# Pre-LN attention and a ternary FFN: the layer norm of x applied to columns that are loaded already turned

## The chip, the cores and the metric

The kernel runs on one core of a Trainium2 chip. The metric is the device time of one execution in microseconds. Before the change three executions took 1631.96, 1631.95 and 1630.19 us, median 1631.95.

## The reference

x has 4 x 2048 rows of 512. A layer norm without weights, attention with 16 heads in a window of 128 to each side, and a residual; then a second layer norm, a quantised linear layer and a residual.

```python
x = x + attn(layernorm(x))
x = x + ffn(layernorm(x))

def layernorm(x):
    return (x - mean(x)) / sqrt(var(x) + 1e-5)

def attn(x):                       # 16 heads of 32
    q, k, v = x @ wq.T + bq, x @ wk.T + bk, x @ wv.T + bv
    scores = q @ k.T * 32 ** -0.5  # allowed where |i - j| <= 128, else -inf
    return softmax(scores) @ v @ wo.T + bo

def ffn(x):
    w_scale = mean(abs(weight))
    q_weight = sign(weight) * (abs(weight) > 0.5 * w_scale)
    i_scale = max(abs(x)) / 127.0
    q_input = clip(round(x / i_scale), -128, 127)
    return q_input @ q_weight.T * w_scale * i_scale + bias
```

## The kernel before

The 8192 rows of x are 64 blocks of 128 rows. A **chunk** is 4 blocks, so there are 16 chunks, and a **step** of the main loop (`step(c, ...)`, once on each engine's own instruction list) handles the attention of one chunk and prepares the next. A step has 16 **slots**. A slot is one block of queries and one group of 4 heads. Every wait is a semaphore written by hand and each engine's list is in program order, so a late instruction holds all that stand behind it on its engine.

In a slot TensorE computes the scores of 4 heads (L1099), transposes the probabilities of the slot before (L1114), transposes `spread` (L1118; the reciprocals of the softmax sums, each repeated over the 32 columns of its head) and computes half of one projection unit before the last two heads and half behind them. `PLAN` says which unit a slot has: K, Q and V of the next blocks, or O, the output projection of a finished block, in slots 2, 6, 10 and 14. A unit is 12 matrix products, since each operand is split in a high and a low part (`_hi`, `_lo`) and three of the four products are kept. In slots 1, 5, 9 and 13 the product of the probabilities of 4 slots with v (L1133) stands ahead of the scores. VectorE takes the maximum of the scores (L857), inverts the sums (L847) and copies half of the transposed probabilities; ScalarE takes the exponentials (L648) and copies the other half. GpSimd makes `spread` first in every slot (`repeat`, L544), then the low part of the K or Q unit of the slot before (`kq_rest`, L517), then, in slots 1, 5, 9 and 13, the low part of the attention output (`low`, L536), and in slots 0, 4, 8 and 12 the residual plus bias (L508).

x goes this way. SyncE loads a chunk of rows two chunks ahead into `x_in` (L358), once the last of the 4 blocks before was transposed. In slots 8 to 11 VectorE takes mean and variance of one block each (`block_stats`, L725 and L728), in slot 12 GpSimd makes the reciprocal root (`rstd`, L469), in slots 12 to 15 VectorE normalises a block (`norm`, L732). In slots 3 to 6 of the next step TensorE transposes a block (`turn_x`, L1041), between the first two heads of the slot before and the projection; ScalarE rounds the result out of PSUM to `xt_hi` (L607) and VectorE subtracts it for `xt_lo` (L741). `xt_hi` and `xt_lo`, with the columns of x on the partitions, feed K, Q and V. The first two chunks are prepared in the **head**, ahead of the loop: chunk 0 wholly, of chunk 1 the statistics and two normalisations, while TensorE computes K and Q of chunk 0. `head_low` (L803) is the low part of such a unit; TensorE begins the loop when the last one is there. GpSimd splits the weights of o in the head, behind `rstd` of chunk 1 (L474). Behind the loop comes the FFN, block by block.

## Time and profile before

| | |
|---|---|
| median of the runs | 1631.95 us |
| the profiled execution | 1633.08 us |
| its span | 1631.3 us |
| TensorE busy | 1598.3 us, 98% |
| VectorE busy | 1230.2 us, 75% |
| ScalarE busy | 1153.8 us, 71% |
| GpSimd busy | 456.1 us, 28% |
| mean granted clock of TensorE | 0.993 |

The span is the time from the first to the last instruction of the profiled execution; its own time is 1.8 us longer. Busy is the time in which an engine had an instruction under way. PE is TensorE, PEld its loads of weights, DVE VectorE, ACT ScalarE, POOL GpSimd, SP SyncE; a "q" behind a name is the engine's sequencer. Matrix products overlap in the pipeline, so the mean duration of one (273 to 442 ns) is longer than the distance between two starts.

### The profile page before, as it was taken

To read this page: it belongs to the slowest core of one execution; us is meant where nothing else is said; L and a number is where in the kernel's file an instruction comes from. 1 tells how busy PE (TensorE), PEld (TensorE's weight loads), DVE (VectorE), ACT (ScalarE), POOL (GpSimd) and SP (SyncE) were. 2 spreads that over 40 slices of the span, in tenths; PEclk is the share of its full clock that TensorE was granted. 3 is DMA by queue.
4 is the path that set the end of the run, shared out by engine and by line. 5 is a ranking of instruction groups with operands and counts; after the bars stand their busy time and mean duration, and the time that the engine had idled before them with its cause. 6 is when DMAs were issued, how large, how long until landed. Compare 5 with 4: busy or idle time off the path is not lost.

```text
span 1631.3 us, 45281 instructions
## 1 busy us (share of the span) xinstructions
PE 1598.3 (98%) x16514; PEld 1259.9 (77%) x16514; DVE 1230.2 (75%) x3717; ACT 1153.8 (71%) x3069; POOL 456.1 (28%) x607
## 2 busy tenths in 40 slices
PE   8999999999999999999999999999999999998699
PEld 7778888787788888777787888787777888776354
DVE  6787777777777877777777777777687777677587
ACT  5676776767676776767777676767677676766487
POOL 5132322313232232323323231323323232333100
PEclk9999999999999999999999999999999999999799
DMA  5100101010100101010010101001010101000498
GB/s 175 40 27 23 45 27 49 19 53 27 53 15 28 53 25 44 28 53 15 28 52 28 43 25 53 28 16 52 27 53 17 52 27 53 15 27 28 147 387 318
DMA packets 47961, 92.83 MB, mean 57 GB/s; under 512 B 3840, under 2 KB 3840, under 8 KB 47744
## 3 DMA queue, kind: packets, MB, share of 16 engines
q1 hardware_dynamic: 47744, 89.93, 16.1%
q8 instruction: 136, 2.23, 0.6%
q14 instruction: 81, 0.66, 0.1%
HBM read 56.37 MB, written 33.55 MB: 55 GB/s over the span
## 4 chain that ended last, share of the span: by engine, by line
PE 95%; DVE 1%; ACT 1%; issue 1%; POOL 0%; POOLq 0%; DVEq 0%; ACTq 0%
PE bank L1114 21%; PE bank L1020 15%; PE bank L1022 14%; PE bank L1021 14%; PE bank L1099 11%; PE bank L1133 10%; PE bank L1223 3%; PE bank L1118 2%; PE bank L1041 2%; PE bank L1220 1%; PE bank L1213 1%; ACT queries_hi L599 0%; ACT kq L601 0%; DVE probs_t L843 0%; DVE probs L857 0%
## 5 line engine op out<-in xcount | busy, mean ns | idle before, releaser
L648 ACT ACTIVATE probs<-probs,neg_max 128x384 f32<-128x384 f32 (+1 forms) x1024 | 610.0, 599 | 10.2 <-DVE neg_max L857 8.1
L857 DVE CUSTOM_DVE_ANT_0 probs<-bank,mask 128x384 f32<-128x384 f32 (+1 forms) x1024 | 508.8, 534 | 49.1 <-PE bank L1099 38.9
L1114 PE MATMUL bank<-ident,probs 128*128 128x128 f32 x2944 | 421.2, 278 | 6.7 <-ACT probs_t L641 3.5
L1114 PEld LDWEIGHTS bank<-ident,probs 128*128 128x128 f32 x2944 | 331.8, 141 | 98.2 <-issue 52.9
L641 ACT COPY probs_t<-bank 128x384 f32<-128x384 f32 (+1 forms) x512 | 238.2, 465 | 231.7 <-PE bank L1114 221.0
L843 DVE COPY probs_t<-bank 128x384 f32<-128x384 f32 (+2 forms) x512 | 311.8, 609 | 72.4 <-PE bank L1118 70.5
L544 POOL COPY spread<-inv_sum 128x128 f32<-128x128 f32 x256 | 74.4, 291 | 942.1 <-DVE inv_sum L847 604.2
L648 ACT ACTIVATION_READ_ACCUMULATOR probs<-probs,neg_max 128x1 f32 x1024 | 194.4, 190 | 0.0
L1133 PE MATMUL bank<-probs_t,v 128*32 128x128 f32 x5888 | 175.9, 275 | 0.8 <-ACT probs_t L641 0.8
L1133 PEld LDWEIGHTS bank<-probs_t,v 128*32 128x32 f32 x5888 | 158.4, 111 | 23.6 <-issue 22.4
L865 DVE TENSOR_TENSOR att<-bank,probs_t 128x512 f32<-128x512 f32 x64 | 44.2, 691 | 157.0 <-PE bank L1133 155.2
L662 ACT CAST att_hi<-att 128x512 fp32r<-128x512 f32 x64 | 39.6, 620 | 162.5 <-DVE att L865 162.5
L1099 PEld LDWEIGHTS bank<-keys_hi,queries_hi 32*128 32x128 f32 x1152 | 53.5, 182 | 83.6 <-issue 81.2
L1020 PE MATMUL bank<-wo_hi,att_hi 128*128 128x512 f32 x256 | 113.3, 442 | 4.5 <-POOL att_lo L536 2.9
L1099 PE MATMUL bank<-keys_hi,queries_hi 32*128 32x384 f32 (+2 forms) x1152 | 115.1, 404 | 1.7 <-DVE queries_lo L803 1.7
L1020 PE MATMUL bank<-xt_hi,wq_hi 128*128 128x512 f32 x256 | 111.6, 436 | 1.0 <-ACTq L603 1.0
L1020 PE MATMUL bank<-xt_hi,wk_hi 128*128 128x512 f32 x256 | 111.4, 435 | 1.1 <-POOL wk_lo L474 1.0
L1020 PE MATMUL bank<-wv_hi,xt_hi 128*128 128x512 f32 x256 | 111.6, 436 | 0.3 <-ACTq L603 0.3
L1022 PE MATMUL bank<-wo_hi,att_lo 128*128 128x512 f32 x256 | 102.0, 399 | 0.0
L1022 PE MATMUL bank<-xt_hi,wq_lo 128*128 128x512 f32 x256 | 101.1, 395 | 0.0
L1022 PE MATMUL bank<-xt_hi,wk_lo 128*128 128x512 f32 x256 | 101.1, 395 | 0.0
L1021 PE MATMUL bank<-wo_lo,att_hi 128*128 128x512 f32 x256 | 101.1, 395 | 0.0
(128 smaller groups left out, 2883.3 us busy)
## 6 DMA issues: line engine op xcount, KB each, us to landing
x_res<-in_L_attn_x_dram SPq DMA_DIRECT2D x64, 256.0 KB, 2.7
out_dram<-x_res SPq DMA_DIRECT2D x64, 256.0 KB, 2.0
out_dram<-v SPq DMA_DIRECT2D x32, 512.0 KB, 6.7
x_in<-in_L_attn_x_dram SPq DMA_DIRECT2D x15, 1024.0 KB, 5.3
probs<-out_dram SPq DMA_DIRECT2D x12, 512.0 KB, 6.5
probs_t<-out_dram SPq DMA_DIRECT2D x12, 512.0 KB, 6.6
x_in<-out_dram SPq DMA_DIRECT2D x8, 512.0 KB, 6.5
x_in<-in_L_attn_x_dram SPq DMA_DIRECT2D x4, 256.0 KB, 3.5
```

What stands on the lines that cost most here:

```text
L544: nc.gpsimd.tensor_copy(spread[:, parity, :, :], inv_sum[:, parity, :].unsqueeze(2).to_broadcast([P, HG, DH])).then_inc(spread_done, 1)
L641: nc.scalar.copy(probs_t[:, n % JOIN, h * WIN + keys[0] * P:h * WIN + keys[1] * P], t_bank[0][:, keys[0] * P:keys[1] * P]).then_inc(out_ac ...
L648: nc.scalar.activation(probs[:, j, cols], probs[:, j, cols], ACT.Exp, bias=neg_max[:, j:j + 1], scale=-1.0, accum_out=row_sum[:, j:j + 1]) ...
L843: nc.vector.tensor_copy(probs_t[:, n % JOIN, h * WIN + lo:h * WIN + hi], t_bank[1][:, lo:hi]).then_inc(out_dve, 1)
L857: nc.vector.tensor_tensor_reduce(out=probs[:, j, cols], in0=scores[h][:, cols], in1=mask[:, cols], scale=-SCALE, scalar=FAR, op0=ALU.add, ...
L1020: nc.tensor.matmul(dst, stat_hi(t), mov_hi(t), start=(t == 0), stop=False)
L1021: nc.tensor.matmul(dst, stat_hi(t), mov_lo(t), start=False, stop=False)
L1022: last = nc.tensor.matmul(dst, stat_lo(t), mov_hi(t), start=False, stop=(t == KT - 1))
L1099: last = nc.tensor.matmul(scores[h][:, at:at + hi - lo], queries[part, g, rows_q], keys_part[part, g, lo:hi], start=(k == 0 and j == 0), s ...
L1114: last = nc.tensor.transpose(t_bank[h % 2][:, j * P:(j + 1) * P], probs[:, parity * HG + h, j * P:(j + 1) * P], ident[:, :])
L1133: last = nc.tensor.matmul(o_bank[h * DH:(h + 1) * DH, g * P:(g + 1) * P], v[:, k, col:col + DH], probs_t[:, n % JOIN, h * WIN + j * P:h * ...
L1223: last = nc.tensor.matmul(bank[:, :], int_cols[b % len(int_cols)][:, t * P:(t + 1) * P], ternary[:, t, :], start=False, stop=(t == KT - 1))
```

## The change

The host passes x a second time, with rows and columns exchanged (`in_x_turned_dram`, 512 x 8192). SyncE loads a chunk of it into `x_in`, now named `x_t`, so x arrives with its columns on the partitions and TensorE transposes no x in the loop. The statistics are still taken over rows: each block of rows is loaded by itself into the new `x_row`, behind the statistics of the block before. Mean and reciprocal root of a row now belong to a column of `x_t`, the same on all partitions. SyncE therefore writes `ln_stat` (1024 values of 4 bytes) to two rows of the output in DRAM, which are overwritten later, waits for it, and reads the 4 KB back into all 128 partitions (`turn_stats`), into the storage of `ternary`. GpSimd subtracts the mean and multiplies (`x_centre`, `x_scale`), 4 operations of 128x512 each, in slots 14, 15, 0, 1 and 2; for chunk 1 in slots 0, 1 and 2 of the first step. ScalarE rounds from SBUF, and GpSimd makes `xt_lo` (`x_rest`), in slots 3 to 6. Chunk 0 is prepared as before. The list of semaphores and the places where `q_scale`, `y_offset` and `bias_rows` now share `x_row` are left out of the diff.

```diff
@@ -60,6 +60,10 @@
 X_SLOT = 3
+LOAD_SLOT, ROW_SLOT, STAT_SLOT = 7, 7, 13
+X_CENTRE = {14: [0], 15: [1, 2], 1: [3]}
+X_SCALE = {15: [0], 0: [1], 2: [2, 3]}
+X_CENTRE_FIRST, X_SCALE_FIRST = {0: [0, 1], 1: [2, 3]}, {1: [0], 2: [1, 2, 3]}
...
@@ -132,6 +138,7 @@
         x_in = sb("x_in", [P, CB, D], F32)
+        x_row = sb("x_row", [P, D], F32)
         x_res = sb("x_res", [P, 2, D], F32)
...
@@ -300,6 +310,9 @@
         wf_stage = x_in
+        x_t = x_in
+        stat_flat = ternary[:, :, :].rearrange("p t n -> p (t n)").bitcast(F32)
+        stat_rows = stat_flat.rearrange("p (i k r) -> p k i r", i=CB, k=2)
...
@@ -355,7 +368,20 @@
             def load_x(c):
-                sp.dma_start(x_in[:, :, :], x_blocks[:, bass.ds(c * CB, CB), :]).then_inc(x_loaded, 16)
+                sp.dma_start(x_t[:, :, :], x_turned[:, :, c * CHUNK:(c + 1) * CHUNK]).then_inc(x_loaded, 16)
+
+            def load_row(c, i):
+                sp.wait_ge(bn_done, c * CB + i)
+                sp.dma_start(x_row[:, :], x_blocks[:, c * CB + i, :]).then_inc(row_loaded, 16)
+
+            def turn_stats(c):
+                sp.wait_ge(rstd_done, c + 2)
+                flat = out_rows[c * CHUNK:c * CHUNK + 2, :].rearrange("a d -> (a d)")
+                sp.dma_start(flat.rearrange("(i k p) -> p i k", i=CB, k=2), ln_stat[:, :, :],
+                             allow_slow_non_contiguous=True).then_inc(stat_out, 16)
+                sp.wait_ge(stat_out, 16 * c)
+                sp.wait_ge(x_normed, (c - 1) * KT)
+                sp.dma_start(stat_flat[:, :], flat.partition_broadcast(P)).then_inc(stat_wide, 16)
...
@@ -374,11 +400,16 @@
             sp.wait_ge(unit_done, HEAD_X_DONE)
+            load_row(1, 0)
             load_x(1)
+            load_row(1, 1)
             load_weight("o")
+            load_row(1, 2)
             sp.dma_start(bias_v[:, :], bv.partition_broadcast(P)).then_inc(bv_loaded, 16)
...
             sp.dma_start(bias_o[:, :], bo.partition_broadcast(P)).then_inc(bo_loaded, 16)
+            load_row(1, 3)
+            turn_stats(1)
...
@@ -392,9 +423,12 @@
                 for s, kind, i, u in us:
-                    if x_in_slot(s, last) == CB - 1:
-
-                        sp.wait_ge(x_turned, (c + 1) * CB)
+                    if ROW_SLOT <= s < ROW_SLOT + CB and c + 2 < CHUNKS:
+                        load_row(c + 2, s - ROW_SLOT)
+                    if s == STAT_SLOT and c + 2 < CHUNKS:
+                        turn_stats(c + 2)
+                    if s == LOAD_SLOT and not last:
+                        sp.wait_ge(x_free, (c + 1) * CB)
                         if isinstance(c, int) and c + 2 >= CHUNKS:
...
@@ -466,7 +500,7 @@
                 pool.wait_ge(eps_done, 1 if part.stop == 1 else k + 2)
-                nc.gpsimd.tensor_tensor(ln_rstd[:, part], ln_stat[:, part, 1], minus_half[:, part],
+                nc.gpsimd.tensor_tensor(ln_stat[:, part, 1], ln_stat[:, part, 1], minus_half[:, part],
                                         ALU.pow).then_inc(rstd_done, 1)
...
@@ -544,6 +578,34 @@
+            def x_centre(k, t):
+                if t == 0:
+                    pool.wait_ge(stat_wide, 16 * k)
+                    pool.wait_ge(x_loaded, 16 * (k + 1))
+                part = x_t[:, t, :].rearrange("p (i r) -> p i r", r=P)
+                nc.gpsimd.tensor_tensor(part, part, stat_rows[:, 0, :, :], ALU.subtract).then_inc(x_centred, 1)
+
+            def x_scale(k, t):
+                pool.wait_ge(x_centred, (k - 1) * KT + t + 1)
+                part = x_t[:, t, :].rearrange("p (i r) -> p i r", r=P)
+                nc.gpsimd.tensor_tensor(part, part, stat_rows[:, 1, :, :], ALU.mult).then_inc(x_normed, 1)
+
+            def x_rest(c, i):
+                cols = slice(i * P, (i + 1) * P)
+                pool.wait_ge(x_high, c * CB + i + 1)
+                nc.gpsimd.tensor_tensor(xt_lo[:, :, cols], x_t[:, :, cols], xt_hi[:, :, cols].bitcast(F32),
+                                        ALU.subtract).then_inc(x_free, 1)
+
+            def x_work(c, s, first):
+                centre, scale = (X_CENTRE_FIRST, X_SCALE_FIRST) if first and s < X_SLOT else (X_CENTRE, X_SCALE)
+                k = c + 1 if s < X_SLOT else c + 2
+                if k >= CHUNKS:
+                    return
+                for t in centre.get(s, ()):
+                    x_centre(k, t)
+                for t in scale.get(s, ()):
+                    x_scale(k, t)
+
             def step(c, half, first, last, phase):
...
@@ -556,12 +618,15 @@
                         kq_rest(done[0], done[1], 1 - half, kq_before(c, s - 1))
+                    if x_in_slot(s, last) is not None:
+                        x_rest(c, x_in_slot(s, last))
                     if s % GROUPS == 1 and not (first and q == 0):
...
                             residual(c * CB - 1 + q, (q + 1) % 2)
+                    x_work(c, s, first)
                     if last and s == 3:
...
@@ -602,10 +667,10 @@
-            def x_split(c, i):
-                act.wait_ge(x_turned, c * CB + i + 1)
-                nc.scalar.copy(xt_hi[:, :, i * P:(i + 1) * P], o_bank[:, :].rearrange("p (t r) -> p t r", t=KT)
-                               ).then_inc(x_high, 1)
+            def x_split(c, i, u_before):
+                act.wait_ge(x_normed, (c + 1) * KT)
+                act.wait_ge(unit_done, u_before + 1)
+                nc.scalar.copy(xt_hi[:, :, i * P:(i + 1) * P], x_t[:, :, i * P:(i + 1) * P]).then_inc(x_high, 1)
...
@@ -722,14 +787,17 @@
-                nc.vector.bn_stats(bn[:, i % 2, :], x_in[:, i, :]).then_inc(bn_done, 1)
+                if k > 0:
+                    dve.wait_ge(row_loaded, 16 * ((k - 1) * CB + i + 1))
+                    dve.wait_ge(stat_out, 16 * (k - 1))
+                nc.vector.bn_stats(bn[:, i % 2, :], x_row[:, :] if k > 0 else x_in[:, i, :]).then_inc(bn_done, 1)
                 dve.wait_ge(bn_done, k * CB + i + 1)
...
-                nc.vector.tensor_scalar(x_in[:, i, :], x_in[:, i, :], ln_stat[:, i, 0:1], ln_rstd[:, i:i + 1],
+                nc.vector.tensor_scalar(x_in[:, i, :], x_in[:, i, :], ln_stat[:, i, 0:1], ln_stat[:, i, 1:2],
                                         ALU.subtract, ALU.mult).then_inc(normed, 1)
...
@@ -818,18 +886,9 @@
                 head_low(u)
-            dve.wait_ge(x_loaded, 2 * 16)
-            for j in range(CB // 2):
+            for j in range(CB):
                 block_stats(j, 1)
-            head_low(HEAD_KQ[2])
-            for j in range(CB // 2, CB):
-                block_stats(j, 1)
-            head_low(HEAD_KQ[3])
-            head_low(HEAD_KQ[4])
-            dve.wait_ge(rstd_done, 3)
-            norm(0, 1)
-            norm(1, 1)
-            head_low(HEAD_KQ[5])
+                head_low(HEAD_KQ[2 + j])
             dve.wait_ge(consts, N_CONST)
...
@@ -886,24 +945,13 @@
                     maximum(n, parity, 3, keys)
-                    if x_in_slot(s, last) is not None:
-                        dve.wait_ge(x_high, c * CB + x_in_slot(s, last) + 1)
-                        x_rest(x_in_slot(s, last), o_bank, x_free)
                     if has_previous:
...
                         x1_stats((s - 1) // GROUPS, half, c * CB - 1 + (s - 1) // GROUPS, done[2])
-                    if first and s in (0, 1):
-                        norm(s + 2, 1)
                     no_more = isinstance(c, int) and c + 2 >= CHUNKS
                     if 8 <= s < 12 and not no_more:
-                        if s == 8:
-                            dve.wait_ge(x_loaded, 16 * 3 + 16 * c if isinstance(c, int) else c * 16 + 48)
                         block_stats(s - 8, c + 2)
-                    if s >= 12 and not no_more:
-                        if s == 12:
-                            dve.wait_ge(rstd_done, c + 4)
-                        norm(s - 12, c + 2)
                     if last and s == SUM_SLOT:
...
@@ -1156,9 +1204,6 @@
                     keys, keys_before = seen(phase, s), seen(phase, s - 1)
-                    x_before = x_in_slot(s - 1, last_step)
-                    if x_before is not None:
-                        pe.wait_ge(x_free, c * CB + x_before + 1)
                     if joined(n):
...
@@ -1166,11 +1211,6 @@
                         turn(n - 1, 1 - parity, 1, keys_before)
-                    if x_in_slot(s, last_step) is not None:
-                        i = x_in_slot(s, last_step)
-                        pe.wait_ge(att_done, max((n + JOIN - 1) // JOIN - 1, 0))
-                        pe.wait_ge(normed, (c + 1) * CB + i + 1)
-                        turn_x(i, o_bank).then_inc(x_turned, 1)
                     mine = unit_in(c, first, last_step, s)
...
@@ -1263,6 +1303,9 @@
         args.append(nc.dram_tensor(f"in_{name}_dram", a.shape, _mybir.dt.from_np(a.dtype), kind="ExternalInput").ap())
+    turned = _np.ascontiguousarray(arrays["in_L0_attn_x_dram"].reshape(ROWS, D).T)
+    arrays["in_x_turned_dram"] = turned
+    args.append(nc.dram_tensor("in_x_turned_dram", turned.shape, _mybir.dt.from_np(turned.dtype), kind="ExternalInput").ap())
     shape, dtype = _OUT
...
     preln_block_kernel(nc, *args)
...
```

In the order below, TensorE, slot 5 of the first step, before: `x_in` holds normalised rows, `bank` is a PSUM bank.

```order
L1114 MATMUL bank<-ident,probs 128x128 x6
L1041 MATMUL bank<-ident,x_in 128x128 x4
L1020 MATMUL bank<-wv_hi,xt_hi 128x512
L1021 MATMUL bank<-wv_lo,xt_hi 128x512
L1022 MATMUL bank<-wv_hi,xt_lo 128x512
```

TensorE at the same place, now.

```order
L1162 MATMUL bank<-ident,probs 128x128 x6
L1068 MATMUL bank<-wv_hi,xt_hi 128x512
L1069 MATMUL bank<-wv_lo,xt_hi 128x512
L1070 MATMUL bank<-wv_hi,xt_lo 128x512
```

The four transpositions of x are gone; nothing else moved on TensorE.

GpSimd before, from slot 14 of the first step to slot 2 of the second.

```order
L544 COPY spread<-inv_sum 128x128
L517 TENSOR_TENSOR queries_lo<-kq,queries_hi 128x512
L544 COPY spread<-inv_sum 128x128 x2
L517 TENSOR_TENSOR queries_lo<-kq,queries_hi 128x512
L508 TENSOR_TENSOR x_res<-x_res,bias_o 128x512
L544 COPY spread<-inv_sum 128x128
L517 TENSOR_TENSOR queries_lo<-kq,queries_hi 128x512
L536 TENSOR_TENSOR att_lo<-att,att_hi 128x512
L544 COPY spread<-inv_sum 128x128
L517 TENSOR_TENSOR queries_lo<-kq,queries_hi 128x512
```

GpSimd there, now; `x_in` is the turned chunk and `ternary` holds the statistics that were read back.

```order
L578 COPY spread<-inv_sum 128x128
L551 TENSOR_TENSOR queries_lo<-kq,queries_hi 128x512
L586 TENSOR_TENSOR x_in<-x_in,ternary 128x512
L578 COPY spread<-inv_sum 128x128
L586 TENSOR_TENSOR x_in<-x_in,ternary 128x512 x2
L591 TENSOR_TENSOR x_in<-x_in,ternary 128x512
L578 COPY spread<-inv_sum 128x128
L551 TENSOR_TENSOR queries_lo<-kq,queries_hi 128x512
L542 TENSOR_TENSOR x_res<-x_res,bias_o 128x512
L591 TENSOR_TENSOR x_in<-x_in,ternary 128x512
L578 COPY spread<-inv_sum 128x128
L551 TENSOR_TENSOR queries_lo<-kq,queries_hi 128x512
L570 TENSOR_TENSOR att_lo<-att,att_hi 128x512
L586 TENSOR_TENSOR x_in<-x_in,ternary 128x512
L578 COPY spread<-inv_sum 128x128
L551 TENSOR_TENSOR queries_lo<-kq,queries_hi 128x512
L591 TENSOR_TENSOR x_in<-x_in,ternary 128x512 x2
```

Eight operations were added, each behind what the slot had.

GpSimd from the head into slot 2 of the first step, now (before, L474 was followed by the rows L544 and L517 alone).

```order
L501 TENSOR_SCALAR ln_stat<-ln_stat 128x4
L503 TENSOR_TENSOR ln_stat<-ln_stat,minus_half 128x4
L508 TENSOR_TENSOR wo_lo<-v,wo_hi 128x512 x4
L586 TENSOR_TENSOR x_in<-x_in,ternary 128x512 x2
L578 COPY spread<-inv_sum 128x128
L551 TENSOR_TENSOR queries_lo<-kq,queries_hi 128x512
L586 TENSOR_TENSOR x_in<-x_in,ternary 128x512 x2
L591 TENSOR_TENSOR x_in<-x_in,ternary 128x512
L578 COPY spread<-inv_sum 128x128
L551 TENSOR_TENSOR queries_lo<-kq,queries_hi 128x512
L591 TENSOR_TENSOR x_in<-x_in,ternary 128x512 x3
```

Here the first two operations on x stand ahead of the first `spread`.

## Rows read from the trace of the kernel before

**Rows 1.** The page: busy time and shares; the chain that ended last.
```profile
PE 1598.3 (98%) x16514; PEld 1259.9 (77%) x16514; DVE 1230.2 (75%) x3717; ACT 1153.8 (71%) x3069; POOL 456.1 (28%) x607
...
PE 95%; DVE 1%; ACT 1%; issue 1%; POOL 0%; POOLq 0%; DVEq 0%; ACTq 0%
```

**Rows 2.** Timeline of TensorE, slots 3 and 7: start, duration in us, count behind x.
```profile
704.04 0.88 PE L1114 MATMUL bank<-ident,probs 128*128 128x128 f32 x6
704.75 0.60 PE L1041 MATMUL bank<-ident,x_in 128*128 128x128 f32 x4
705.11 0.48 PE L1020 MATMUL bank<-wv_hi,xt_hi 128*128 128x512 f32 x1
...
728.82 0.87 PE L1114 MATMUL bank<-ident,probs 128*128 128x128 f32 x6
729.45 0.47 PE L1020 MATMUL bank<-wv_hi,xt_hi 128*128 128x512 f32 x1
```

**Rows 3.** Timeline of VectorE, the normalisation in slots 12 and 13.
```profile
666.32 1.54 DVE L732 TENSOR_SCALAR x_in<-x_in,ln_stat,ln_rstd 128x512 f32<-128x512 f32 x1
...
674.09 0.54 DVE L732 TENSOR_SCALAR x_in<-x_in,ln_stat,ln_rstd 128x512 f32<-128x512 f32 x1
```

**Rows 4.** Timeline of GpSimd, slots 12 to 15; in brackets idle time and its releaser.
```profile
663.78 1.04 POOL L469 TENSOR_TENSOR ln_rstd<-ln_stat,minus_half 128x4 f32<-128x4 f32 x1
...
666.28 1.29 POOL L508 TENSOR_TENSOR x_res<-x_res,bias_o 128x512 f32<-128x512 f32 x1
670.80 0.29 POOL L544 COPY spread<-inv_sum 128x128 f32<-128x128 f32 x1 [3.23 <-DVE inv_sum L847]
...
672.30 1.29 POOL L536 TENSOR_TENSOR att_lo<-att,att_hi 128x512 fp32r<-128x512 f32 x1
675.13 0.29 POOL L544 COPY spread<-inv_sum 128x128 f32<-128x128 f32 x1 [1.54 <-DVE inv_sum L847]
676.22 1.30 POOL L517 TENSOR_TENSOR queries_lo<-kq,queries_hi 128x512 fp32r<-128x512 f32 x1 [0.80 <-ACT kq L601]
681.25 0.29 POOL L544 COPY spread<-inv_sum 128x128 f32<-128x128 f32 x1 [3.73 <-PE bank L1114]
```

**Rows 5.** Timeline of TensorE, slots 14, 15 and 0.
```profile
676.24 0.50 PE L1020 MATMUL bank<-wo_hi,att_hi 128*128 128x512 f32 x1
...
683.46 0.27 PE L1118 MATMUL bank<-ident,spread 128*128 128x128 f32 x1
...
688.68 0.27 PE L1118 MATMUL bank<-ident,spread 128*128 128x128 f32 x1
```

**Rows 6.** The DMAs: issues by line, KB each, median us from issue to landing.
```profile
x_res<-in_L_attn_x_dram SPq DMA_DIRECT2D x64, 256.0 KB, 2.7
out_dram<-x_res SPq DMA_DIRECT2D x64, 256.0 KB, 2.0
...
v<-in_L_attn_wo_dram SPq DMA_DIRECT2D x1, 1024.0 KB, 9.3
...
kq<-in_L_ffn_bias_dram SPq DMA_DIRECT2D x1, 256.0 KB, 4.9
```

**Rows 7.** Timeline of VectorE, the statistics of a block in slots 9 and 10.
```profile
650.73 0.68 DVE L725 BATCH_NORM_STATS2 bn<-x_in 128x6 f32<-128x512 f32 x1
...
655.94 0.68 DVE L725 BATCH_NORM_STATS2 bn<-x_in 128x6 f32<-128x512 f32 x1
```

**Rows 8.** Timeline of the head and the first two slots, three engines.
```profile
21.61 0.69 DVE L725 BATCH_NORM_STATS2 bn<-x_in 128x6 f32<-128x512 f32 x1
...
27.78 5.36 POOL L474 TENSOR_TENSOR wo_lo<-v,wo_hi 128x512 fp32r<-128x512 f32 x4
...
31.94 0.74 DVE L803 SCALAR_TENSOR_TENSOR queries_lo<-bank,bias_q,queries_hi 128x512 fp32r<-128x512 f32 x1
...
32.73 0.39 PE L1099 MATMUL bank<-keys_hi,queries_hi 32*128 32x256 f32 x4 [1.67 <-DVE queries_lo L803]
...
39.63 0.27 PE L1118 MATMUL bank<-ident,spread 128*128 128x128 f32 x1
```

**Rows 9.** Windows, stretch, then busy us and count of PE, PEld, DVE, ACT, POOL; PEclk, DMA share, GB/s.
```profile
1535.00:1540.00 5.00, 1.30 (x9) 0.75 (x9) 4.05 (x13) 3.19 (x5) 0.00 (x0) 0.50 0.00 0
```

More of the change, by code:

```diff
@@ L677, in step @@
                     if x_in_slot(s, last) is not None:
-                        x_split(c, x_in_slot(s, last))
+                        x_split(c, x_in_slot(s, last), unit_in(c, first, last, s - 1)[2])
                     exponential(n, parity, 1, keys)
```

17 lines of the change are left out of this document (11 added, 6 removed).

## The prediction, made before the changed kernel ran

> **What bounds the kernel now.** I read the page first. TensorE is busy 1598.3 of 1631.3 us, and the chain that ended last runs 95% over TensorE [rows 1]: whatever leaves TensorE's list shortens the run, until another engine is late. Then I read the timeline of TensorE slot by slot. In a slot that turns a block of x, the transposes of the probabilities (L1114) start at 704.04, the four of x (L1041) at 704.75 and the projection at 705.11; in a slot without x the same transposes start at 728.82 and the projection at 729.45 [rows 2]. No idle time is noted ahead of any of them, so the loop here is back to back and the four transposes cost what the two distances differ by. Last came the timeline of GpSimd over slots 11 to 15, because it receives the work, and that of TensorE for when it needs GpSimd's product.
>
> The sum is made against the profiled execution: 1633.1 us, of which the span is 1631.3. That is 1.1 us over the median of the runs, 1631.95, so I take 1 us off at the end.
>
> **What goes.** (a) From L1114 to the projection it is 705.11 - 704.04 = 1.07 us with x and 729.45 - 728.82 = 0.63 without [rows 2]. So one block of x costs 0.44 us. Sixty blocks are turned in the loop (15 steps of 4); the four of the head stay. 60 x 0.44 = **-26.2 us** (0.436 unrounded). (b) VectorE loses 60 normalisations (0.54 us each when GpSimd rests [rows 3]) and 60 subtractions. It is not on the chain [rows 1], so this counts as nothing, but it widens the margin that TensorE's saving needs: a slot without x already runs back to back with the same exponentials, maxima and copies around it [rows 2]. (c) ScalarE's rounding copy stays, with SBUF instead of PSUM as source: nothing, either way, off the chain.
>
> **What GpSimd gets.** Twelve tensor operations of 128x512 per chunk: 4 subtract the mean, 4 multiply, 4 make the low part. Those of this size take 1.30 us here [rows 4], so 15.6 us a chunk and 234 us in 15 chunks on top of 456.1 [rows 1]. As an average that is harmless; what matters is whether `spread`, which opens every slot on GpSimd, is still in time. The tightest slot is 15: `spread` runs at 681.25 [rows 4] and now three operations of 1.3 follow, to 685.4. TensorE turns the next `spread` at 688.68 [rows 5], so GpSimd has until 688.4 for work that ends at 685.4 plus 0.3. From slot 13 to 14 there are 4.33 us between the two `spread` (670.80, 675.13 [rows 4]); slot 1 is its like and will hold 0.25 + 3 x 1.3 = 4.15. Slot 14 adds one operation behind 676.22, slots 0 and 2 add one and two. Every backlog ends before the next `spread` or well before TensorE wants it. The 4 low parts in slots 3 to 6 wait for ScalarE's copy in the middle of a slot; in slot 5 one of them goes ahead of `att_lo`, for which the output projection of slot 6 waits. Slots 13 and 14 are their like: `att_lo` ends at 673.6 and is wanted at 676.24 [rows 4, 5], so 2.6 us are free; the inserted part takes 1.3 and, as I put it, 0.4 of waiting for ScalarE. Cost in the loop: 0. The cover is gone, by slot 15, when an operation takes over (688.4 - 0.3 - 681.5) / 3 = 2.2 us.
>
> The strided operand is not shown by the trace: I bound it by 1.3 us (contiguous 512 elements) below and 1.54, which VectorE's normalisation took when GpSimd was busy against 0.54 alone [rows 3], as the size of one collision above. Here the page "SBUF — State Buffer" of the Trainium skill, section "Who interferes with whom", says that VectorE's two-port instructions and GpSimd's lock each other out for a whole instruction. By that rule the trace agrees (1.54 against 0.54), and by it the change takes away the very victims, and adds nothing to the sum.
>
> **The round trip of the statistics.** GpSimd has rstd at 664.8 (663.78 + 1.04 [rows 4]). SyncE then writes 1024 values of 4 bytes to DRAM, waits, and reads them back into every partition (512 KB). GpSimd waits for the second landing at 677.5, the end of the operation that began at 676.22 [rows 4]; TensorE needs the `spread` behind it at 683.46 [rows 5]. So the trip may take 12.7 us before GpSimd waits, and 683.46 - 0.4 (the copy and the handing over) - 1.3 - 664.8 = 17.0 us before TensorE does. The scattered write is not in the trace. Nearest rows: 256 KB out in 2.0 us, below; 9.3 us behind a deep queue, above [rows 6]. The broadcast: one of 256 KB took 4.9, a plain load of 256 KB 2.7 [rows 6]. I take 2.7 + 5 = 7.8 us with the issue; the ends are 4.7 and 18.6. On this the page "DMA: Bandwidth & Descriptors" of the Trainium skill, section on the measured HBM→SBUF transfers, has about 10.5 ns a packet; an estimate from it is 64 packets an engine, 0.7 us over the fixed part, which would leave the trip near 7.8. Its specifications also warn that pieces under 512 B are read, changed and written; that speaks for the upper end. Cost in the loop: 0 at 7.8.
>
> **Row loads.** Each block's rows come in only when the statistics of the block before are done. Issued after 651.4, due at 655.94 [rows 7]: 4.5 us for a landing of 2.7 [rows 6]. Cost 0; a late one would hold VectorE, and the maxima that ScalarE and TensorE wait for stand behind it there. Stores queued behind them on SyncE become ready later than they do. x itself (1 MB) is asked for at slot 7 and due at slot 14.
>
> **The head.** Here nothing covers the trip. Four fetches run one behind another on VectorE's statistics: first statistics at 21.61 [rows 8], second row lands about 25, the third is queued behind the weights of o and lands about 28.8, the fourth is issued at 29.6 and lands at 32.3, statistics to 33.7. The last low part of Q stands behind them: 33.7 instead of 31.94 [rows 8], **+1.8**. Then rstd on GpSimd to 35.2, four splits of o to 40.6 (5.36 us [rows 8]), and the trip to 35.2 + 7.8 = 43.0. In slot 0 GpSimd must wait for it and subtract twice: 45.6, so the first `spread` exists at 45.9. TensorE wants it at 39.63 [rows 8] + 1.8 = 41.4: **+4.5**. In slots 1 and 2 GpSimd has 3 and 3 operations more and is behind by about 0.5 each time, **+1**. Head together +7.3. Its ends: 2 (fetches fully covered, trip 4.7) and 18 (trip 18.6). A TensorE that stands for 5 us may also get the lower clock: at 1535 to 1540, after it had stood idle, 0.50 was granted while it was busy 1.30 us of 5 [rows 9]. Nothing to 3 us more; I take 0.7.
>
> **Sum.** 1633.1 - 26.2 + 7.3 + 0.7 = 1614.9, less 1: **1614 us**.
>
> **Rivals.**
> A, the forecast, with a head between 5 and 11: 1611 to 1618.
> B, a cheap head: the trip takes under 5 us and the fetches are covered. 1633.1 - 26.2 + 2 - 1 = 1608. For it: 2.0 and 2.7 us landings. Against it: the order of the fetches, which is forced.
> C, GpSimd is too slow, but not by much: strided operands or collisions push its operations to 2.5 us or so, and `spread` is late by 0.3 x 3 in slot 15 and as much again in slots 1 and 2. 15 chunks x 0.7 = 10 us back: 1624. For it: `spread` stands behind the added work in program order, in nine slots of 16. Against: 1.29 and 1.30 us in three rows of the kind, with VectorE busy beside them [rows 4].
> D, slower: the round trip of 4-byte pieces is late in the loop. Place: GpSimd's first subtraction in slot 14, in each of 14 chunks. Every us above 17.0 costs 14 us there, and each above 7.8 one in the head. 26.2 is eaten when 14(T - 17.0) + (T - 7.8) + 8 = 26.2, T = 17.6 us. At T = 18.6: 1633.1 - 26.2 + 8 + 10.8 + 22.4 - 1 = 1647. For it: 1024 pieces, and two transfers one behind the other. Against: nothing else is in the queue then.
> E, the saving isn't realised as ScalarE or VectorE now holds the slots of x: 1633.1 + 8 - 1 = 1640. Against it speaks slot 7, back to back at the shorter length [rows 2].
>
> **Chances.** A 0.66, B 0.12, C 0.10, D 0.09, E 0.03. The time is A's, 1614. The range: A and B whole and C's better part, 1606 to 1624; A's own is 1611 to 1618. A measurement of this kernel tells 0.2%, 3 us, from no change. Faster: A, B and C, 0.88, of which C's worse end is no change: faster 0.86, same 0.03, slower 0.11 (D and E, less a part of E).
>
> **What would show it.** Right: 16 instead of 256 instances of the transposes of x; 15 slots x 4 shorter by 0.44 us; no idle time of TensorE before `spread` from the second chunk on; GpSimd's new rows near 1.3 us, busy near 690 us in all; one wait of some 4 to 5 us before the first or second `spread` in the head. Wrong: waits of GpSimd for the read-back of the statistics in slot 14 that recur every 94 us (D); new rows above 2.2 us (C); gaps in the slots of x that ScalarE or VectorE ends (E); the first score of the loop, now at 32.73 [rows 8], later than 36 us (the fetches were worse than I took them).

## The result: slower, outside the range

The changed kernel takes 1699.32 us (median of 4 runs, 1695.42 to 1699.55), against 1631.95 us before in the same session: ratio 1.040, 95% interval 1.039 to 1.042. The forecast was 1614 us, range 1606 to 1624. Of the page after: busy time, chain, one group and two DMA issues.

```profile
span 1697.6 us, 45015 instructions
PE 1613.9 (95%) x16263; PEld 1263.6 (74%) x16274; DVE 1156.8 (68%) x3597; ACT 1150.1 (68%) x3069; POOL 681.3 (40%) x787
PE 91%; issue 4%; ACT 1%; DVE 1%; POOL 1%; POOLq 0%; ACTq 0%; DVEq 0%
L596 POOL TENSOR_TENSOR xt_lo<-x_in,xt_hi 128x512 fp32r<-128x512 f32 x60 | 77.5, 1292 | 89.1 <-ACT xt_hi L673 89.1
x_row<-in_L_attn_x_dram SPq DMA_DIRECT2D x60, 256.0 KB, 2.6
ternary<-out_dram SPq DMA_DIRECT2D x15, 512.0 KB, 3.8
```

Of its list of waits (engine and line, what was waited for, us in total, times, longest):

```profile
DVE att L924 <- remote: 107.0, 14, 9.1
PE bank L1147 <- issue: 36.9, 22, 4.0
POOL x_in L586 <- issue: 9.3, 1, 9.3
```

GpSimd's operations take 1.29 us and its busy time is the predicted size (681.3, against 456.1 in [rows 1]). But TensorE, with 240 transpositions fewer, is busy 15.6 us longer, and 4% of the chain is now "issue". Two of the waits are new: VectorE's `att`, which closes the product with v, waits 14 times and 107 us in all, and TensorE's scores stand 36.9 us for "issue", that is for nothing that the profile shows. 14 is the number of steps whose statistics go out inside the loop.

In a slot that takes a block of x, the transposes of the probabilities are now followed by the projection 0.63 us later, as in a slot without x before ([rows 2]). The first score of the loop comes 1.97 us later than in [rows 8]. Timeline of TensorE, after:

```profile
34.70 0.39 PE L1147 MATMUL bank<-keys_hi,queries_hi 32*128 32x256 f32 x4 [3.59 <-DVE queries_lo L871]
...
656.59 0.87 PE L1162 MATMUL bank<-ident,probs 128*128 128x128 f32 x6
657.22 0.47 PE L1068 MATMUL bank<-wv_hi,xt_hi 128*128 128x512 f32 x1
```

Slot by slot, measured from the first score of one to the first of the next, slots 3 to 6 lost 0.42 to 0.44 us each, as forecast. Slot 13 grew from 4.98 us to 10.06 in the mean of steps 1 to 14 (step 14 writes nothing and kept its length, so a step that writes grew by 5.5), and from 5.07 to 11.95 in the first, step 0. The account of the span, 1631.3 to 1697.6: -25.6 in slots 3 to 6, where the forecast had -26.2; +78.0 for slot 13, in 14 steps; +14.3 for the head and the first two slots. The sum is 66.7, the measured difference 66.3; small changes of other slots make up the rest.

One such slot in the timeline of after (start, duration): the statistics' write (L380) and read-back (L384) on SyncE's queue, TensorE, then VectorE and GpSimd.

```profile
605.52 0.39 SPq L380 DMA_DIRECT2D out_dram<-ln_stat  x1
613.80 0.33 SPq L384 DMA_DIRECT2D ternary<-out_dram  x1
...
607.61 2.83 PE L1181 MATMUL bank<-probs_t,v 128*32 128x128 f32 x96
610.37 0.44 PE L1147 MATMUL bank<-keys_hi,queries_hi 32*128 32x256 f32 x3
613.40 0.77 PE L1147 MATMUL bank<-keys_hi,queries_hi 32*128 32x128 f32 x3 [2.59 <-issue]
...
614.25 0.69 DVE L924 TENSOR_TENSOR att<-bank,probs_t 128x512 f32<-128x512 f32 x1 [7.18 <-remote]
...
622.00 0.29 POOL L578 COPY spread<-inv_sum 128x128 f32<-128x128 f32 x1 [4.00 <-DVE inv_sum L906]
...
624.43 1.29 POOL L586 TENSOR_TENSOR x_in<-x_in,ternary 128x512 f32<-128x512 f32 x1
```

SyncE can issue the read-back only 8.3 us after the write. While the write is under way TensorE finishes the product with v, begins the scores of the next slot, and after three of their matmuls stands for 2.59 us between two products of one line, whose operands are the same tiles; the second has no semaphore to wait for. VectorE stands too, and for longer. The last product with v is recorded as done at 610.44, and VectorE needs nothing else for `att`, but it begins only at 614.25: the signal that the product is done is recorded at 614.23. In all 14 steps this signal came 3.7 to 5.7 us behind the end of the product; in the kernel before it never took over 0.05 us. GpSimd, which gets the statistics, is not late: it starts `x_in` at 624.43 with no wait noted.

Windows of after (stretch, its length, busy us and count of PE, PEld, DVE, ACT, POOL, then PEclk):

```profile
46.50:56.70 10.20, 4.10 (x20) 2.84 (x21) 0.64 (x2) 1.03 (x2) 6.87 (x7) 0.50 0.16 53
609.50:613.30 3.80, 1.31 (x39) 0.96 (x30) 0.00 (x0) 0.00 (x0) 0.00 (x0) 0.98 0.00 0
613.10:619.90 6.80, 6.50 (x38) 5.70 (x39) 3.33 (x11) 2.30 (x6) 2.78 (x3) 0.50 0.22 80
```

The stop is followed by 6.8 us at a granted clock of 0.50 (1.2 GHz). In all steps together the trace has 64.9 us at 0.50 within the loop (none in before), and half of a busy stretch at that clock is lost: up to 32 us. The visible stops of TensorE over 0.4 us sum to 35.3 us in the slots 13 of steps 1 to 13 and 3.3 in the first. So of the 78 us about half is standing and somewhat less than half is the lower clock behind it.

In the head the same write was issued at 35.59, the read-back at 45.99:

```profile
49.83 2.48 POOL L586 TENSOR_TENSOR x_in<-x_in,ternary 128x512 f32<-128x512 f32 x2 [9.30 <-issue]
...
52.60 0.48 PE L1166 MATMUL bank<-ident,spread 128*128 128x128 f32 x1 [9.22 <-POOL spread L578]
```

### The profile page after: what moved, and what is told of

The parts are those of the page before. It is cut to its first block, busy times and chain, and to the rows that moved or that the text cites. A ratio compares the mean times of both kernels' runs of the same rounds, so it can differ in the third digit from the quotient of the medians.

```text
span 1697.6 us, 45015 instructions
## 1 busy us (share of the span) xinstructions
PE 1613.9 (95%) x16263; PEld 1263.6 (74%) x16274; DVE 1156.8 (68%) x3597; ACT 1150.1 (68%) x3069; POOL 681.3 (40%) x787
## 4 chain that ended last, share of the span: by engine, by line
PE 91%; issue 4%; ACT 1%; DVE 1%; POOL 1%; POOLq 0%; ACTq 0%; DVEq 0%
PE bank L1162 21%; PE bank L1068 15%; PE bank L1070 14%; PE bank L1069 14%; PE bank L1147 11%; PE bank L1181 10%; PE bank L1263 3%; PE bank L1166 2%; PE bank L1253 1%; PE bank L1260 1%; ACT queries_hi L664 0%; ACT kq L666 0%; POOL wo_lo L508 0%; DVE probs L916 0%; DVE probs_t L902 0%
## 5 line engine op out<-in xcount | busy, mean ns | idle before, releaser
L1162 PE MATMUL bank<-ident,probs 128*128 128x128 f32 x2944 | 431.6, 282 | 8.9 <-ACT probs_t L706 3.5
L1162 PEld LDWEIGHTS bank<-ident,probs 128*128 128x128 f32 x2944 | 340.6, 144 | 101.2 <-issue 56.4
L1147 PE MATMUL bank<-keys_hi,queries_hi 32*128 32x384 f32 (+2 forms) x1152 | 122.7, 406 | 25.4 <-issue 21.7
L1147 PEld LDWEIGHTS bank<-keys_hi,queries_hi 32*128 32x128 f32 x1152 | 57.4, 183 | 108.9 <-issue 104.3
L1068 PE MATMUL bank<-xt_hi,wq_hi 128*128 128x512 f32 x256 | 118.6, 463 | 1.2 <-ACTq L668 1.0
L596 POOL TENSOR_TENSOR xt_lo<-x_in,xt_hi 128x512 fp32r<-128x512 f32 x60 | 77.5, 1292 | 89.1 <-ACT xt_hi L673 89.1
L1147 PE MATMUL bank<-keys_hi,queries_lo 32*128 32x384 f32 (+2 forms) x1152 | 95.5, 323 | 14.3 <-issue 14.3
L1070 PE MATMUL bank<-xt_hi,wq_lo 128*128 128x512 f32 x256 | 107.3, 419 | 0.0
L1069 PE MATMUL bank<-xt_lo,wq_hi 128*128 128x512 f32 x256 | 106.8, 417 | 0.0
```

The lines of the kernel that those rows point to most:

```text
L596: nc.gpsimd.tensor_tensor(xt_lo[:, :, cols], x_t[:, :, cols], xt_hi[:, :, cols].bitcast(F32), ALU.subtract).then_inc(x_free, 1)
L1068: nc.tensor.matmul(dst, stat_hi(t), mov_hi(t), start=(t == 0), stop=False)
L1069: nc.tensor.matmul(dst, stat_hi(t), mov_lo(t), start=False, stop=False)
L1070: last = nc.tensor.matmul(dst, stat_lo(t), mov_hi(t), start=False, stop=(t == KT - 1))
L1147: last = nc.tensor.matmul(scores[h][:, at:at + hi - lo], queries[part, g, rows_q], keys_part[part, g, lo:hi], start=(k == 0 and j == 0), s ...
L1162: last = nc.tensor.transpose(t_bank[h % 2][:, j * P:(j + 1) * P], probs[:, parity * HG + h, j * P:(j + 1) * P], ident[:, :])
```

## The experiments

All are ratios to the kernel before, run on the same chip. Slot lengths are again from score to score, in the mean of steps 1 to 14, of which 13 hold a write.

**1. The write in another layout, the write alone, a read alone, the statistics turned first.** Four kernels. In the first the pieces are 32 bytes and lie in a row; the values then reach the wrong places, which changes what is computed and no time.

```diff
-                sp.dma_start(flat.rearrange("(i k p) -> p i k", i=CB, k=2), ln_stat[:, :, :],
-                             allow_slow_non_contiguous=True).then_inc(stat_out, 16)
+                sp.dma_start(flat.rearrange("(p i k) -> p i k", i=CB, k=2), ln_stat[:, :, :]).then_inc(stat_out, 16)
```

> The changed kernel, but the statistics go to DRAM as 128 contiguous pieces of 32 B (one for each partition) instead of 1024 pieces of 4 B, so the values read back stand in another order; waits, sizes, read-back and all other work are the same. Theory W (the scattered write holds the DMA engines for 8 to 10 us, the instruction packets that travel by the same engines come late, TensorE runs out of instructions in slot 13 and gets the lower clock after it): the write is done in 2 to 3 us, slot 13 falls from 10.06 us back to 5.0, 14 x 5 = 70 us go, and the head gets about 10 us shorter: 1613 to 1620 us. Theory B (the read-back of 512 KB out of one 4 KB place, or the waits of GpSimd for it, is what stops TensorE): nothing changes, 1690 to 1700 us.

The second is the kernel before with nothing but the scattered write added; the third has 1024 reads of 4 bytes in its place.

```diff
+            def write_stats(c):
+                sp.wait_ge(rstd_done, c + 2)
+                flat = out_rows[c * CHUNK:c * CHUNK + 2, :].rearrange("a d -> (a d)")
+                sp.dma_start(flat.rearrange("(i k p) -> p i k", i=CB, k=2), ln_stat[:, :, :],
+                             allow_slow_non_contiguous=True).then_inc(stat_out, 16)
...
+                    if s == 13 and c + 2 < CHUNKS:
+                        write_stats(c + 2)
```

> The kernel before, with only the scattered write added: in slot 13 of steps 0 to 13 SyncE writes the 1024 statistics as 4-byte pieces to DRAM; nobody reads them. Theory W: slot 13 of TensorE is 5 us longer in each of 14 steps, 1695 to 1710 us. Theory B: within 3 us of the kernel before, 1629 to 1636 us.

> The kernel before, with 1024 pieces of 4 B read out of DRAM into a small SBUF tile instead of written to DRAM, at the same place. If it is the number of small pieces that holds the engines, slot 13 is 5 us longer as with the write, about 1700 us. If it is that they are written to DRAM, the read costs nothing: 1629 to 1640 us. Theory B: 1629 to 1636 us.

The fourth lets TensorE transpose the 128x8 statistics, so that 8 pieces of 512 bytes go out.

```diff
+                nc.tensor.transpose(t_bank[1][0:2 * CB, WIN:WIN + P], ln_stat[:, :, :].rearrange("p i k -> p (i k)"), ident[:, :])
...
+                sp.dma_start(flat.rearrange("(q r) -> q r", r=P), stat_t[:, :]).then_inc(stat_out, 16)
```

> The changed kernel with the statistics turned by one transposition of TensorE (128x8 to 8x128, in slot 13, and in slot 1 of the first step), copied by VectorE and written to DRAM as 8 pieces of 512 B; everything else as in the changed kernel. Theory W: slot 13 about 5.1 us, no idle time of TensorE there; the first step still waits about 7 us for the read-back: 1614 to 1622 us. Theory B: 1690 to 1700 us.

| kernel | us | ratio (95%) | slot 13 |
|---|---|---|---|
| 32-byte pieces in a row | 1611.69 | 0.987 (0.985 to 0.988) | 4.98 |
| before + scattered write | 1692.41 (one run) | | 9.05 |
| before + 1024 reads of 4 bytes | 1632.49 (one run) | | 4.98 |
| statistics turned by TensorE | 1618.7 | 0.991 (0.989 to 0.993) | 5.08 |

The scattered write alone, with nothing else of the change in the kernel and nobody waiting for it in the same step, makes the kernel before 59 us slower, a little less than expected, by a stop in the same place in 12 of the 14 steps. SyncE and TensorE of that kernel:

```profile
590.14 0.40 SPq L365 DMA_DIRECT2D out_dram<-ln_stat  x1
...
592.23 2.83 PE L1146 MATMUL bank<-probs_t,v 128*32 128x128 f32 x96
594.99 0.44 PE L1112 MATMUL bank<-keys_hi,queries_hi 32*128 32x256 f32 x5
599.58 0.58 PE L1112 MATMUL bank<-keys_hi,queries_hi 32*128 32x128 f32 x2 [4.16 <-issue]
```

Not all its stops are like this one. Two steps later, with the write at 790.28, TensorE goes on behind the product with v through scores, transposes and half a projection, and then stands until ScalarE's `probs_t` comes. What is late is VectorE's `att`, which needs only that product. TensorE and VectorE of that step:

```profile
792.37 2.83 PE L1146 MATMUL bank<-probs_t,v 128*32 128x128 f32 x96
...
797.34 0.40 PE L1035 MATMUL bank<-xt_hi,wq_lo 128*128 128x512 f32 x1
...
800.05 0.69 DVE L878 TENSOR_TENSOR att<-bank,probs_t 128x512 f32<-128x512 f32 x1 [6.76 <-remote]
...
801.81 1.09 PE L1127 MATMUL bank<-ident,probs 128*128 128x128 f32 x4 [4.08 <-ACT probs_t L652]
```

The same two operations in the kernel before:

```profile
666.94 2.83 PE L1133 MATMUL bank<-probs_t,v 128*32 128x128 f32 x96
...
669.83 0.69 DVE L865 TENSOR_TENSOR att<-bank,probs_t 128x512 f32<-128x512 f32 x1 [1.98 <-PE bank L1133]
```

Before, `att` begins 0.07 us behind the end of the product; here 4.86, while TensorE itself is at work for half of that time. Of the 19 stops of TensorE over 0.4 us behind a write in this kernel, 13 are put down to "issue" and 6 to `probs_t`.

With pieces of 32 bytes SyncE goes on after 1.77 us instead of 8.28, and slot 13 (first scores at 569.80 and 575.00) is whole:

```profile
564.95 0.34 SPq L380 DMA_DIRECT2D out_dram<-ln_stat  x1
566.72 0.33 SPq L383 DMA_DIRECT2D ternary<-out_dram  x1
...
569.80 0.46 PE L1146 MATMUL bank<-keys_hi,queries_hi 32*128 32x256 f32 x8
...
575.00 0.46 PE L1146 MATMUL bank<-keys_hi,queries_hi 32*128 32x256 f32 x8
```

So the whole loss in the loop belongs to the write and to the way its pieces lie, not to GpSimd, the row loads or the waits. 1024 reads of 4 bytes landed in 2.2 us (median) and cost nothing, so it isn't the number of pieces as such.

The statistics turned by TensorE save the loop as well (slot 13 within 0.1 us), but in the head they can go out only at 41.76, behind TensorE's transposition in slot 1, and the first `spread` is waited for 5.9 us: 7 us more than with the pieces in a row.

**2. The cheap write kept, the old head, and two variants of the write.** The 32-byte pieces again, and GpSimd finds its values by a step of 8 elements, so that the whole of the change's computation is there:

```diff
-        stat_rows = stat_flat.rearrange("p (i k r) -> p k i r", i=CB, k=2)
+        stat_rows = stat_flat.rearrange("p (r i k) -> p k i r", i=CB, k=2)
...
+                sp.dma_start(flat.rearrange("(p i k) -> p i k", i=CB, k=2), ln_stat[:, :, :]).then_inc(stat_out, 16)
```

> The changed kernel with two access patterns altered: the statistics are written as 128 contiguous pieces of 32 B, and GpSimd reads the copy that comes back with a step of 8 values, so all values are the right ones. If GpSimd's operation stays at 1.3 us with that step: as with the permuted values, 1610 to 1614 us. If the step costs it more than 2.2 us an operation, `spread` is late in slot 15 and it is 1620 or more.

Measured: 1614.68 us, ratio 0.989 (0.988 to 0.991), between the two expectations, as the operation is. The stepped operand costs 0.36 us an operation (L585 and its like; L595 has none). Groups of GpSimd in this kernel:

```profile
L585 POOL TENSOR_TENSOR x_in<-x_in,ternary 128x512 f32<-128x512 f32 x60 | 98.1, 1650 | 0.6 <-issue 0.5
L595 POOL TENSOR_TENSOR xt_lo<-x_in,xt_hi 128x512 fp32r<-128x512 f32 x60 | 77.4, 1289 | 89.1 <-ACT xt_hi L672 89.1
```

The trip in the head is short. Timeline of SyncE and GpSimd:

```profile
35.43 0.35 SPq L380 DMA_DIRECT2D out_dram<-ln_stat  x1
36.86 0.33 SPq L383 DMA_DIRECT2D ternary<-out_dram  x1
...
40.86 3.17 POOL L585 TENSOR_TENSOR x_in<-x_in,ternary 128x512 f32<-128x512 f32 x2 [0.50 <-issue]
```

The next kernel is that one with chunk 1 prepared in the head as before (rows into `x_in`, VectorE normalises, TensorE transposes in the first step), so that no round trip stands in the head.

```diff
             def load_x(c):
+                if c == 1:
+                    sp.dma_start(x_in[:, :, :], x_blocks[:, CB:2 * CB, :]).then_inc(x_loaded, 16)
...
-            load_row(1, 3)
-            turn_stats(1)
```

> As the kernel with 32-byte pieces and stepped reading, but chunk 1 is prepared the way the kernel before does it (rows normalised by VectorE, transposed by TensorE in slots 3 to 6 of the first step), so nothing in the head waits for a read-back. 56 instead of 60 blocks are saved: 14 x 4 x 0.436 = 24.4 us off the kernel before and a head as before: 1607 to 1611 us. If the head of the changed kernel costs nothing by itself, it is 1.7 us slower than with the new head.

Measured: 1607.89 us, ratio 0.985 (0.984 to 0.987), the best of all: 25 us under the kernel before and 91 under the changed one. Its first score is at 32.84, as in before.

Then two variants of the kernel before with the scattered write added, as in the first group: pieces 1 KB apart from each other, and the write begun a slot later, when the unit of slot 13 is done.

```diff
+                apart = out_rows[c * CHUNK:(c + 1) * CHUNK, :].rearrange("r d -> (r d)").rearrange("(e p w) -> p e w", p=P, w=D // 2)
+                sp.dma_start(apart[:, :, 0], ln_stat[:, :, :].rearrange("p i k -> p (i k)"),
```

> The kernel before with the scattered write alone, 1024 pieces of 4 B as before, but each 1 KB from the next instead of 4 B, so that no two pieces fall into one 512-byte stretch of DRAM. If pieces that share a stretch hold each other up: back to 1629 to 1640 us. If each small write costs by itself: 1685 to 1700 us as with neighbouring pieces (1692.4).

Measured: 1632.26 us (one run), slot 13 4.98. The same 1024 pieces, and no loss.

```diff
+                    if s == 14 and c + 2 < CHUNKS:
+                        sp.wait_ge(unit_done, u)
+                        write_stats(c + 2)
```

> The kernel before with the same scattered write, neighbouring pieces, but begun when the unit of slot 13 is done, so that its 8 to 10 us lie over slots 14 and 15, in which TensorE takes about 100 instructions in 5 us, and not over the 192 instructions that the product with v takes in 2.8 us. If TensorE stands because its instructions come late, the wait is shorter than 4.1 us a step, under 2: 1635 to 1665 us. If the write stops TensorE in another way, the loss is as before, only in slots 14 or 15: 1685 to 1700 us.

Measured: 1633.39 us (one run), under both expectations, and no slot longer, although the last completion that the trace records still comes 7.4 to 11.3 us after the issue. (Of the 16 completions of a write with pieces side by side the trace often has fewer, so these are lower ends.) So a slow write is not harmful by itself; it depends on what TensorE does meanwhile. The DMA views of a stretch of some 10 us behind the write (queue, packets, MB, share of 16 engines) show the one transfer of 16 KB of instructions that falls in it: here that of the changed kernel, 604 to 616:

```profile
q8 instruction: 1, 0.02, 1.9%
```

That of this kernel, 680 to 690:

```profile
q8 instruction: 1, 0.02, 2.3%
```

And that of the 32-byte pieces, 564 to 574:

```profile
q8 instruction: 1, 0.02, 0.6%
```

A share of 1.9% of 16 engines over 12 us is 3.6 us for this packet, 2.3% over 10 us is 3.7, and 0.6% is 0.9. In all of before none takes over 1.94 us. Transfers of instructions are drawn out by the write, whether TensorE feels it or not.

**3. Where it hurts, and how many pieces it takes.** The place of the write in the kernel before, with a constant tile as its source, and a quarter of the pieces.

```diff
+                    if s == 8 and c + 2 < CHUNKS:
+                        sp.wait_ge(unit_done, u + 1)
+                        write_stats(c + 2)
```

> The kernel before with 1024 scattered pieces of 4 bytes in 14 steps, as in the run of the scattered write alone (1692 us), but begun when the projection of slot 8 is done, just ahead of the product with v at the end of that slot, and with a constant tile as source. Theory 'late instructions' (TensorE uses up its instructions in any dense product with v while the pieces block their transfer): slot 9 grows by 2 to 5 us in each of 14 steps and slot 13 is as before: 1662 to 1695 us. Rival 'something special to slot 13' (its matmuls, its waits, its place in the code): slot 9 unchanged, 1631 to 1637 us.

Measured: 1695.69 us, ratio 1.039 (1.037 to 1.041). Slot 9 grew by 3.22 us and slot 10 by 1.10, slot 13 was as before, so slot 13 is no special place. But slot 9 grew in 8 of the 14 steps, not in each, and slot 10 alone in the other six. Of the 20 stops of TensorE over 0.4 us, 17 are ended by a signal of VectorE or ScalarE and only 3 are put down to "issue", one of them this:

```profile
576.47 0.40 SPq L364 DMA_DIRECT2D out_dram<-bias_v  x1
...
587.32 0.87 PE L1125 MATMUL bank<-ident,probs 128*128 128x128 f32 x3 [5.19 <-issue]
```

```diff
+                    if s == 10 and c + 2 < CHUNKS:
```

> The same write begun when the projection of slot 10 is done. Slots 11 and 12 follow; the next product with v begins some 10 us later, when the pieces (7 to 11 us) are nearly through. Theory 'late instructions': no slot grows by more than 0.5 us, 1631 to 1640 us. Rival 'the blocked transfer stops TensorE wherever it is put, and the run with the write in slot 14 was an exception': slot 11 grows by 3 to 5 us, 1675 to 1695 us.

Measured: 1653.11 us, ratio 1.013 (1.011 to 1.014): a third of the loss. Slot 11 is unchanged (5.08), slot 12 grew by 0.46 and slot 13 by 0.84. Neither expectation held in size: slot 11 speaks against the rival, but "nothing over 0.5 us" was wrong. The completions came as late as 12.8 us after the issue, and so reached the next product with v, which in the step shown stopped behind the first of its four parts:

```profile
773.77 0.86 PE L1144 MATMUL bank<-probs_t,v 128*32 128x128 f32 x24
775.89 2.27 PE L1144 MATMUL bank<-probs_t,v 128*32 128x128 f32 x72 [1.26 <-issue]
```

```diff
+                sp.dma_start(flat[0:2 * P].rearrange("(k p) -> p k", k=2), ln_stat[:, 0, :],
```

> The write of the kernel before's scattered run, at the same place in slot 12, with a quarter of the pieces: 256 pieces of 4 bytes, 1 KB. If the time of the write is by piece (7 to 10.7 us for 1024), it ends 2.5 to 4 us after issue, before the product with v has used up what TensorE holds, and nothing is lost: 1631 to 1637 us. If the cost is in a fixed part of such a write, the slot grows as with all pieces: 1680 to 1695 us.

Measured: 1675.62 us, ratio 1.027 (1.025 to 1.029). A miss: 256 pieces still complete 8.6 to 11.8 us after the issue, no sooner than 1024. Slot 13 grew by 2.17 and slot 12 by 0.27, unevenly: some steps lost nothing, the first 7.35 us. Among those that lost nothing are some whose instruction packet took 3.5 us or more.

**4. From what distance pieces are harmless.** 1024 pieces again, in slot 12, 64 bytes and 512 bytes apart.

```diff
+                apart = out_rows[c * CHUNK:(c + 1) * CHUNK, :].rearrange("r d -> (r d)")[0:2 * CB * P * 16].rearrange("(e p w) -> p e w", p=P, w=16)
```

> The kernel before with 1024 pieces of 4 bytes written in slot 12, each 64 bytes from the next (64 KB of addresses in all; the scattered run has them side by side in 4 KB, the run with pieces apart 1 KB from each other in 1 MB). Theory 'pieces of one stretch of 512 bytes wait for each other': eight pieces share one, so the write takes 2.4 to 4 us and nothing is lost, 1631 to 1637 us. Rival 'it is the nearness of all of them': the write takes 7 us or more and slot 13 grows, 1670 to 1695 us.

> The same with the pieces 512 bytes apart. Both theories expect 2.4 to 4 us for the write and 1631 to 1637 us; if the write is still slow here, only distances of 1 KB and more are harmless, and the rule would be about what lies further out than one stretch of 512 bytes.

Measured: 1631.37 and 1631.68 us, ratios 0.999 (0.998 to 1.000) and 1.000 (0.999 to 1.001). The trace's line on the DMA from `ln_stat`, for 64 bytes:

```profile
DMA to landing us min/median/max: 2.3/2.7/4.0
```

And for 1 KB:

```profile
DMA to landing us min/median/max: 2.4/2.8/3.8
```

The same count and size of pieces, 64 bytes apart: 2.7 us, and nothing lost. Side by side: 8.3 to 10.7 us until SyncE goes on in the changed kernel, and up to 12.8 us to the last recorded completion in the others. Distances below 64 bytes, other than 4, were not tried.

## Why the prediction was wrong

**What held.** Of the 0.44 us per block 0.43 came back, in all slots 3 to 6. GpSimd's operations took 1.29 to 1.30 us and every `spread` of slots 14, 15 and 0 was in time. The row loads (2.6 us) and ScalarE's copy from SBUF cost nothing. VectorE lost its work without a gain. The first score of the loop came at 34.70 (forecast 34.5). With the cheap write, contiguous statistics and all the rest of the change, the time is 1611.7 us, in the forecast's own 1611 to 1618.

**The step that failed** is "Cost in the loop: 0 at 7.8" in the part on the round trip. It asked only who waits for the data. Measured that way it was even right: from the issue of the write to the landing the trip took 13.2 to 14.5 us in the loop, below the 17.0 worked out from [rows 4, 5], from which TensorE's `spread` would be late, and slots 14 and 15 kept their length. Rival D, late statistics in slot 14, is therefore not what happened, though it ended on the right side. The cost, 78 us, lies in slot 13, before anybody waits for the statistics: the write, while under way, stops TensorE, which does not take part in it. No case of mine priced a transfer by what it does to engines that don't use it.

**The term that was mis-sized** is the trip itself: 7.8 us taken, 14.1 in the head (35.59 to 49.7), within the ends 4.7 and 18.6. With it TensorE waited 9.2 us for the first `spread`, and slot 1 grew by 10.8, not 4.5. The lower clock was a term of 0.7 in the sum: at 36.3 to 39.7 and 46.5 to 56.7 the grant was 0.50, and the second stretch lies mostly in that wait; with the fetches (+2.0) and 1.6 us in slot 0 the head took 14.3 instead of 7.3 + 0.7. With 32-byte pieces the trip is 5.3 us (35.43 to 40.7) and the head costs 1.8 for the first score plus 5.7 in the first step, together 7.5 (92.0 us against 88.0 and the 1.75 that the four blocks save), which was the forecast's size, the stepped operand included.

**Packets and small pieces.** From the page "DMA: Bandwidth & Descriptors" of the Trainium skill, section on the measured HBM→SBUF transfers, I had an estimate of 0.7 us over the fixed part for 1024 packets. The reads (2.2 us) and the pieces 64 bytes apart (2.7) bear that out; side by side the measurement decides against it, 8.3 to 10.7 us. Its section "Specifications" says that below 512 bytes a transfer is read, changed and written. I used that for the upper end. But pieces 64 bytes apart are as small, and cost nothing: being small is not what is dear here, lying side by side is.

**Shown and open.** Shown: the scattered write alone makes the loss (60 us in slot 13 of the kernel before, against 78 in the changed one, and nothing with 32-byte pieces); its neighbourhood does, since size and count were held and only the distance changed; its place relative to TensorE's dense stretch decides how much is lost; a granted clock of 0.50 (seen before after an idle stretch too, [rows 9]) follows the stops in 13 of the 14 steps.

Open is how the write stops TensorE, and two accounts stand. The first is that its instructions come late, and no run proves it. For it: in the changed kernel all 22 stops over 0.4 us are put down to "issue", 15 of them at a product that has no semaphore to wait for; transfers of instructions took up to 3.6 us beside the write (4.5 in the kernel with the write in slot 8) against 1.94 at most in before; and a product with v issues 96 matmuls, each with a load of weights, in 2.8 us, more than any other stretch, so that it would use up a stock fastest. Against it: packets of over 3.5 us passed in some steps without a stop; stops came in steps where the packet in the trace took 0.9 to 1.4 us, though it then began later (5.8 to 6.7 us behind the write, where it is mostly 4.0 to 4.9 with 32-byte pieces); and in three steps (writes at 991.92, 1283.82 and 1380.72) the one packet beside the write had ended 1.7 to 2.8 us before TensorE stopped.

The second account is that the signals between the engines come late. For it: the signal of the product with v was 3.7 to 5.7 us late in all 14 steps of the changed kernel and 3.4 to 4.8 us in 10 of the 14 of the scattered write alone, and VectorE began each time 0.02 us behind it; in the step at 790.28 TensorE was not short of instructions; with the write in slot 8 most stops are ended by a signal of VectorE or ScalarE; and in before and in all runs whose pieces are not side by side, this signal never took over 0.06 us. Against it as the only cause: the 15 stops at products that wait for no signal. Both may come of one thing, and no experiment separates them. Also open is why 256 pieces take as long as 1024. Both have 128 pieces in each 512 bytes of addresses; if those go one after another, 9 us are 70 ns each (an estimate from 9/128), but no run here separates them.

## What to carry to other kernels

Before a small DMA is priced at nothing, look at how its pieces lie in DRAM: 4-byte pieces written side by side from different partitions took 8.3 to 10.7 us here and stopped TensorE, while the same pieces 64 bytes apart, 32-byte pieces in a row, or letting the reader do the stepping cost nothing measurable in the loop. Ask of a transfer not only who waits for it but who runs beside it. When an engine stands, look also at the others: one that begins long after what it needs was done shows that more is late than the instructions of the first. When a stall is listed as "issue" or "remote" and recurs with one DMA, add that DMA alone to the old kernel: one run settled what no reading of the changed kernel could.

## What the runs showed that I had not expected

- 256 scattered pieces took as long as 1024 (8.6 to 11.8 us), and 1024 reads of 4 bytes 2.2 us.
- A transfer of 4 KB on SyncE's queue drew out the transfers of 16 KB of instructions, 3.6 us instead of 1.1 in the mean, and single stops of TensorE of up to 5.9 us came with it.
- The signal that TensorE's product with v was done reached VectorE 3.7 to 5.7 us late in every step of the changed kernel that writes, against 0.05 us before.
- A stop of 2.6 us was followed by 6.8 us at a granted clock of 0.50, so that the loss was about double what the waits show.
- GpSimd with one operand read at a step of 32 bytes took 1.65 us instead of 1.29, 28% more. "GPSIMD Engine Reference" of the Trainium skill, section "Performance pitfalls for Q7 kernels", has 50% for reads with a step over 8 bytes; here one of the two inputs was stepped.
